# Scans of a recurrence with two of sixteen lower bounds added by VectorE, an earlier first result, and zero products in the tail

## The chip, the cores and the metric

The program runs on the 8 cores of one Trainium2 chip. Every core computes two of the sixteen batches, alone, with the same instructions. The metric is the time of one execution in device microseconds (us), that of the slowest core; the median of several executions is compared.

## The reference

Two layers act on x (16 batches of 128 tokens, 128 wide). The first is a graph attention of four iterations, added to x. The second is a clipped state-space recurrence; only its end matters here. Cut to that:

```
xn = layernorm(silu(conv(x @ W_in.T)))            # 256 channels
Bm, Cm, dt = split(xn @ W_xproj.T, 3)             # 16 states each
Ad = 1 - tanh(A_log) * (tanh(dt @ W_dt.T + b_dt) * 0.01)
h  = clip(h * Ad[t] + Bd[t] x xn[t], -10, 10)     # step t, 16 states x 256 channels
y  = Cm[t] . h + D * xn
out = x + (y * silu(gate)) @ W_out.T
```

## The kernel before

All data of a core stays on the chip; matmuls are float32 (two passes each) except the bound products, which are bfloat16. Semaphores join five instruction streams written out by hand, one per engine, so the order on an engine is that of the source.

The recurrence is turned into a clip of running sums. Divided by the product of the decays, the state is a running sum of inputs held between a time-dependent upper bound and a lower bound. With the running sum S and the bound c(t) = 10 / product, the kernel computes V(t) = min(max(V(t-1), low(t)), high(t)), where high = S + c and low = S - c. The output needs only V, weighted by Cm and summed over the states, and a linear part that is added elsewhere.

The work is cut into 16 units, 8 per batch. A unit has 4 groups of 128 rows (16 states x 8 channels) by 128 time steps: a tile of 128 x 512. A unit u goes through these steps:

- E: the outer product of inputs and channels, on ScalarE, GpSimd or VectorE (`outer`, `outer_states`).
- `upper(u)` on TensorE: four products E x TRI give the running sums in a PSUM bank (four banks take turns), and one bfloat16 product of `bound_sel` and Y3 adds c to the bank. It signals `hi_product`.
- `upper(u)` on ScalarE copies the bank to HI: the upper bound, 128 x 512. It signals `hi_ready`.
- `lower(u)` on TensorE waits for that copy, then a second bfloat16 product adds -2c to the bank, which then holds the lower bound. It signals `lo_product`.
- `scan(u)` on VectorE: four scans of 128 x 128, the lower bound from PSUM and the upper one from HI, into V. It signals `v_ready`.
- `weigh(u)` on GpSimd multiplies V by CR (the rows of Cm) into HI; for unit 15 VectorE does it (`weighted`). It signals `q_ready`.
- `collect(u)` on TensorE: four products sum over the states and place the channels.

Four units make half a batch's y. Then VectorE's `gate(b, c)` makes Z, TensorE's `project_out(b, c)` multiplies it by W_out, and after both halves VectorE's `result(b)` adds x into OUT, which SyncE stores. Batch 0 is units 0 to 7, batch 1 units 8 to 15.

On TensorE a table `side` places the other work between the units: `upper(u)`, `lower(u - 1)`, then what `side[u]` holds. In the tail, behind `upper(15)`, come `collect(11)`, `lower(15)`, the collects of 12 to 14, half of the last projection, `collect(15)` and the other half. `stay_warm(n, where)` issues n bfloat16 products of the zero tile `idle`, 512 columns each, into a bank that nobody reads; the kernel before uses it only at the start.

Of the kernel before, what the change touches and what calls it, by code (L numbers as in the profile page):

```python
# [48 lines left out]
MAGIC = 1597463007.0  # L49
ROOT_STEPS = 3  # L50
NV = 6
WARM = (8, 6, 2, 1, 4, 4)
ACT_RUNS = ((5, 8), (12, 16))
NBANKS = 4
# [29 lines left out]
def build_program(nc, xT, adj, w128, mask, rows, ind, bits, small, w16, out):  # L84
    with ExitStack() as ctx:
        def sb(name, shape, dt=F32):
            return ctx.enter_context(nc.sbuf_tensor(name, shape, dt))
# [104 lines left out]
        TRI = sb("TRI", [P, B, S])  # L192
        MT = sb("MT", [P, B, S])
        CR = sb("CR", [P, B, S])
        E = sb("E", [P, UNITS, GU * P])
        HI = sb("HI", [P, UNITS, GU * S])
        V = sb("V", [P, NV, GU * S])
# [9 lines left out]
        def row(name, a=0, b=None):  # L207
# [18 lines left out]
            th_ready tha_ready a_ready ia_ready ia_turned inv_ready p1_ready rest_ready p2_ready y3_ready  # L226
            y3_blank
            inv_turned at_ready bt_ready ct_ready bc_turned bc_kept mt_product mt_ready cr_product cr_ready xd_ready xq_ready
            e_dve_ready e_pool_ready e_act_ready hi_product hi_ready lo_product v_ready q_ready q_last_ready y_product z_ready
            out_product out_ready out_stored  # L230
            """.split()}
        block = ctx.enter_context(nc.Block())
# [6 lines left out]
        def cols(b):  # L239
            return slice(b * S, (b + 1) * S)  # L240
# [38 lines left out]
        def scan_bank(u):  # L279

            return bank[(u + 2) % NBANKS]

        def outer(e, u, first=0, groups=GU):

# [31 lines left out]
        def _(pe):  # L316
            def mm(o, a, b, start=True, stop=True, **k):
                return nc.tensor.matmul(o, a, b, start=start, stop=stop, **k)  # L318
# [261 lines left out]

            def lower(u):

                pe.wait_ge(s["hi_ready"], u + 1)
                mm(scan_bank(u), *bounds(u, 1), False, True, skip_group_check=True).then_inc(s["lo_product"], 1)

            def y_half(b, c):
# [2 lines left out]
            def collect(u):  # L589

                b, c, j = u // UPB, u % UPB // GU, u % GU
                if u < UNITS - 1:
                    pe.wait_ge(s["q_ready"], u + 1)
                else:
                    pe.wait_ge(s["q_last_ready"], 1)
                for g in range(GU):
                    x = mm(y_half(b, c)[32 * g:32 * g + 32, :], w("sel", 32 * j, 32 * j + 32),
                           HI[:, u, g * S:(g + 1) * S], False, j == GU - 1)
                if j == GU - 1:
                    x.then_inc(s["y_product"], 1)  # L600

            def collects(a, b):

                for u in range(a, b):
                    collect(u)

            def skip_part(b):

                pe.wait_ge(s["xd_ready"], b + 1)
                pe.wait_ge(s["mt_ready"], b + 1)  # L610
                pe.wait_ge(s["cr_ready"], b + 1)
                for c in range(OC):
                    mm(y_half(b, c), XD[:, b, c * P:(c + 1) * P], ident, True, False)

# [5 lines left out]
            def weights_everywhere(b):  # L620

                pe.wait_ge(s["bc_kept"], b + 1)
                mm(bank[6 + b][:, 256:256 + S], onehot, BCR[:, b, S:2 * S]).then_inc(s["cr_product"], 1)

            def linear_part(b):
# [8 lines left out]
            def project_out(b, c):  # L634

                pe.wait_ge(s["z_ready"], OC * b + c + 1)
                x = mm(bank[4 + b][:, S:2 * S], w("wout", c * D, (c + 1) * D), Z[:, b, c * S:(c + 1) * S], c == 0, c == OC - 1)
                if c == OC - 1:
                    x.then_inc(s["out_product"], 1)
# [27 lines left out]
                    3: lambda: turn_products(1), 5: lambda: (skip_part(0), add_linear(0)),  # L667
                    7: lambda: (rows_of_bc(1), collects(0, 3)),
                    8: lambda: (weights_everywhere(1), linear_part(1), collect(3)), 9: lambda: (skip_part(1), add_linear(1)),
                    11: lambda: collects(4, 8), 13: lambda: [project_out(0, c) for c in range(OC)], 14: lambda: collects(8, 11), 15: lambda: collect(11)}  # L670
            for u in range(UNITS):
                upper(u)
                if u >= 2:
                    lower(u - 1)
                if u in side:
                    side[u]()
            lower(UNITS - 1)
            collects(12, UNITS - 1)
            project_out(B - 1, 0)
            collect(UNITS - 1)  # L680
            project_out(B - 1, 1)
# [2 lines left out]
        def _(v):  # L684
# [282 lines left out]

            def scan(u):

                v.wait_ge(s["lo_product"], u + 1)  # L970
                if u >= NV:
                    v.wait_ge(s["q_ready"], u - NV + 1)
                for g in range(GU):
                    x = nc.vector.tensor_tensor_scan(V[:, u % NV, cols(g)], scan_bank(u)[:, cols(g)], HI[:, u, cols(g)], 0.0, ALU.max, ALU.min)  # L974
                x.then_inc(s["v_ready"], 1)

            v.wait_ge(s["rows_loaded"], 16)
# [54 lines left out]
            for u in range(UPB + 1, UNITS):  # L1032
                scan(u)
                if u == UPB + 3:
                    gate(0, 1)
                if u == UNITS - 2:
                    result(0)
                    gate(B - 1, 0)
            v.wait_ge(s["v_ready"], UNITS)
# [6 lines left out]
        def _(act):  # L1046
# [106 lines left out]

            def keep_weights(b):
                act.wait_ge(s["cr_product"], b + 1)
                a_(CR[:, b, :], bank[6 + b][:, 256:256 + S], ACT.Copy).then_inc(s["cr_ready"], 1)

            def upper(u):
# [53 lines left out]
            upper(10)  # L1212
            outer_states(1, 12, 4)
            for u in range(11, UNITS):
                upper(u)

        @block.gpsimd
        def _(pool):
# [194 lines left out]
```

## Time and profile before

| | us |
|---|---|
| three runs | 94.32, 94.40, 94.46 |
| profiled execution, its own time | 94.53 |
| span of its slowest core (core 3) | 92.8 |
| outside the span | 1.73 |

| engine | busy us | share of the span |
|---|---|---|
| TensorE (PE) | 83.5 | 90% |
| VectorE (DVE) | 65.9 | 71% |
| GpSimd (POOL) | 47.1 | 51% |
| ScalarE (ACT) | 41.0 | 44% |

The shares are means over stages with different limits: the attention layer takes about half of the span, the units of the recurrence run from about 53 us on. Times of the trace are microseconds from the start of the span. The granted clock is a share of TensorE's full 2.4 GHz; 0.50 is 1.2 GHz. A matmul's row shows its modelled end, so the spacing of starts is the better measure of what a matmul takes from TensorE.

### The profile page before, as it was taken

To read this page: it belongs to the slowest core of one execution; us is meant where nothing else is said; L and a number is where in the kernel's file an instruction comes from. 1 tells how busy PE (TensorE), PEld (TensorE's weight loads), DVE (VectorE), ACT (ScalarE), POOL (GpSimd) and SP (SyncE) were. 2 spreads that over 40 slices of the span, in tenths; PEclk is the share of its full clock that TensorE was granted. 3 is DMA by queue.
4 is the path that set the end of the run, shared out by engine and by line. 5 is a ranking of instruction groups with operands and counts; after the bars stand their busy time and mean duration, and the time that the engine had idled before them with its cause. 6 is when DMAs were issued, how large, how long until landed. Compare 5 with 4: busy or idle time off the path is not lost.

```text
span 92.8 us, 1990 instructions; the slowest of 8 cores (90.8 to 92.8 us)
## 1 busy us (share of the span) xinstructions
PE 83.5 (90%) x689; PEld 63.4 (68%) x689; DVE 65.9 (71%) x221; ACT 41.0 (44%) x127; POOL 47.1 (51%) x76
## 2 busy tenths in 40 slices
PE   5999998999995999999989879899999999999370
PEld 2447796877875779686877658769877778875130
DVE  4020559776878788687277899989899975975931
ACT  6002325524434343432553697888567663422000
POOL 3000105999997000000023199999999959485500
PEclk9999999999999999999999999999999999999965
DMA  1998198820000000000000000000000000000000
GB/s 45 195 200 238 57 200 272 238 81 4 0 0 0 7 0 0 4 0 0 0 7 0 0 0 4 4 0 0 7 0 0 0 0 7 0 0 0 28 0 28
DMA packets 2091, 3.77 MB, mean 41 GB/s; under 512 B 257, under 2 KB 1298, under 8 KB 2082
## 3 DMA queue, kind: packets, MB, share of 16 engines
q1 hardware_dynamic: 1648, 3.29, 13.8%
q10 hardware_dynamic: 434, 0.36, 1.9%
q8 instruction: 5, 0.08, 0.4%
q14 instruction: 4, 0.03, 0.1%
HBM read 3.52 MB, written 0.13 MB: 39 GB/s over the span
## 4 chain that ended last, share of the span: by engine, by line
PE 55%; POOL 17%; DVE 14%; issue 11%; ACT 0%; POOLq 0%; DVEq 0%
PE banks L318 54%; POOL HI L293 7%; POOL E L288 6%; DVE V L974 3%; DVE ES L776 2%; POOL XQ L1256 2%; POOL XD L1262 2%; DVE L L692 1%; DVE L L689 1%; PE banks L420 1%; DVE HI L293 1%; DVE Z L692 1%; DVE WXG L689 1%; DVE EL L692 1%; POOL root L1274 1%
## 5 line engine op out<-in xcount | busy, mean ns | idle before, releaser
L974 DVE TENSOR_TENSOR_SCAN V<-banks,HI 128x128 f32<-128x128 f32 x64 | 21.6, 399 | 3.9 <-PE banks L318 3.9
L293 POOL TENSOR_TENSOR HI<-V,CR 128x512 f32<-128x512 f32 x15 | 19.6, 1310 | 4.4 <-DVE V L974 4.4
L318 PE MATMUL banks<-TRI,E 128*128 128x128 f32 x128 | 17.7, 281 | 0.2 <-DVE E L288 0.2
L318 PEld LDWEIGHTS banks<-TRI,E 128*128 128x128 f32 x128 | 15.9, 191 | 2.0 <-issue 1.1
L1048 ACT ACTIVATE HI<-banks 128x512 f32<-128x512 f32 x16 | 9.5, 594 | 11.1 <-PE banks L318 10.9
L1267 POOL TENSOR_TENSOR root<-root_of,consts 128x1 f32<-128x1 f32 x2 | 1.3, 652 | 18.5 <-DVE root_of L689 18.5
L318 PE MATMUL banks<-Y,BITS 128*128 128x512 bf16 x32 | 9.9, 380 | 0.7 <-ACT HI L1048 0.6
L1048 ACT ACTIVATE E<-XN,BT 128x96 f32<-128x96 f32 (+1 forms) x32 | 10.0, 377 | 0.0
L318 PE MATMUL banks<-XC,W 128*128 128x128 f32 x44 | 9.3, 293 | 0.0
L318 PE MATMUL banks<-idle 128*128 128x512 bf16 x21 | 8.1, 531 | 1.0 <-DVE idle L694 1.0
L776 DVE TENSOR_REDUCE ES<-banks 128x128 f32<-128x512 f32 x8 | 5.5, 690 | 2.7 <-PE banks L318 2.7
L288 POOL TENSOR_TENSOR E<-XN,BT 128x512 f32<-128x512 f32 x6 | 6.3, 1066 | 2.0 <-DVE E L288 2.0
L318 PEld LDWEIGHTS banks<-XC,W 128*128 128x128 f32 x44 | 6.7, 190 | 0.6 <-DVE WXC L692 0.2
L318 PE MATMUL banks<-HI,W 128*32 128x128 f32 x128 | 5.4, 287 | 1.6 <-POOL HI L293 1.4
L1048 ACT ACTIVATE U<-banks 128x128 f32<-128x128 f32 x8 | 2.2, 278 | 8.2 <-PE banks L318 8.2
L318 PEld LDWEIGHTS banks<-HI,W 128*32 128x32 f32 x128 | 3.1, 111 | 3.9 <-POOL HI L293 1.9
L318 PEld LDWEIGHTS banks<-idle 128*128 128x128 bf16 x21 | 2.6, 138 | 4.3 <-issue 3.1
L1227 POOL CAST IDENT<-BITS 128x128 f32<-128x128 bf16 x1 | 0.3, 290 | 8.9 <-DMA BITS<-bits 8.9
L1048 ACT ACTIVATE EX<-EL,nmax 128x128 f32<-128x128 f32 x8 | 3.2, 400 | 3.5 <-DVE nmax L785 3.5
L318 PE MATMUL banks<-R,L 8*128 8x128 f32 x64 | 4.0, 321 | 0.7 <-DVE L L689 0.2
L1048 ACT ACTIVATE PR<-EX,rsum 128x128 f32<-128x128 f32 x8 | 3.2, 402 | 3.1 <-DVE rsum L789 3.1
L318 PE MATMUL banks<-PP,AREP 128*104 128x128 f32 x16 | 3.5, 302 | 0.9 <-DVE PP L692 0.9
(175 smaller groups left out, 174.0 us busy)
## 6 DMA issues: line engine op xcount, KB each, us to landing
ROWS<-rows SPq DMA_DIRECT2D x1, 912.0 KB, 6.8
W<-w SPq DMA_DIRECT2D x2, 256.0 KB, 4.2
W<-w SPq DMA_DIRECT2D x1, 512.0 KB, 7.9
W<-w SPq DMA_DIRECT2D x2, 192.0 KB, 6.5
W<-w SPq DMA_DIRECT2D x1, 320.0 KB, 6.9
W<-w SPq DMA_DIRECT2D x1, 288.0 KB, 3.5
XT<-xT ACTq DMA_DIRECT2D x1, 128.0 KB, 4.2
ADJ<-adj ACTq DMA_DIRECT2D x1, 128.0 KB, 5.0
```

The costliest lines, as they stand in the source:

```text
L288: return e.tensor_tensor(E[:, u, first * P:(first + groups) * P].rearrange("p (g n c) -> p g n c", n=NST, c=CG), x4, b4, ALU.mult)
L293: return e.tensor_tensor(HI[:, u, :].rearrange("p (g t) -> p g t", g=GU), V[:, u % NV, :].rearrange("p (g t) -> p g t", g=GU), CR[:, u // ...
L318: return nc.tensor.matmul(o, a, b, start=start, stop=stop, **k)
L420: nc.tensor.transpose(bank[U_BANK[n % B]][:, TP], PR[:, n, :], ident).then_inc(s["p_turned"], 1)
L689: return nc.vector.tensor_scalar(o, a, s1, s2, op0) if op1 is None else nc.vector.tensor_scalar(o, a, s1, s2, op0, op1)
L692: return nc.vector.scalar_tensor_tensor(out=o, in0=a, scalar=sc, in1=b, op0=op0, op1=op1)
L776: nc.vector.tensor_reduce(ES[:, n, :], banks[:, 0:TYPES, cols(n % B)].rearrange("p k j -> p j k"), AX.X, ALU.max).then_inc(s["es_ready"], 1)
L974: x = nc.vector.tensor_tensor_scan(V[:, u % NV, cols(g)], scan_bank(u)[:, cols(g)], HI[:, u, cols(g)], 0.0, ALU.max, ALU.min)
L1048: return nc.scalar.activation(o, i, f, bias=bias, scale=scale, **k)
L1256: nc.gpsimd.tensor_copy(XQ[:, b, c * P:(c + 1) * P].rearrange("p (g j q) -> p j g q", j=GU, q=CG), XN[:, b, c * P:(c + 1) * P].rearrange(" ...
L1262: tt(XD[:, b, :], XQ[:, b, :], row("dskip"), ALU.mult).then_inc(s["xd_ready"], 1)
L1267: tt(root[:, 0, b:b + 1], root_of[:, 0, b:b + 1], consts[:, 3:4], ALU.pow).then_inc(s["norm_root"], 1)
```

## The change

Units 11 and 13 (`LOWS`) lose their ScalarE copy and their lower product. The bank of such a unit stays the upper bound; VectorE adds WIDTH to it (128 time steps, the same for all four groups of the unit) and writes the sum, the lower bound, to HI. The scan takes its two bounds from the swapped places. WIDTH is -2c for batch 1, made once by a new product of 128 columns in `weights_everywhere(1)`, and kept by a new ScalarE copy in `keep_weights(1)`.

Three things move. `result(0)` and `gate(1, 0)` on VectorE go from behind scan 14 to behind scan 13. `collect(11)` on TensorE goes from behind `upper(15)` to ahead of it. Between `collect(13)` and `collect(14)` TensorE runs four zero products.

```
+LOWS = (11, 13)
+        WIDTH = sb("WIDTH", [P, S])
+        def bounded_by_pe(u):
+            return len([x for x in range(u + 1) if x not in LOWS])
...
             def lower(u):
-                pe.wait_ge(s["hi_ready"], u + 1)
+                pe.wait_ge(s["hi_ready"], bounded_by_pe(u))
...
             def skip_part(b):
                 pe.wait_ge(s["cr_ready"], b + 1)
+                if b == B - 1:
+                    pe.wait_ge(s["bound_kept"], 1)
...
             def weights_everywhere(b):
                 pe.wait_ge(s["bc_kept"], b + 1)
+                if b == B - 1:
+                    mm(bank[6 + b][:, 0:S], bound_sel[:, 1, :], Y3[:, b, :])
                 mm(bank[6 + b][:, 256:256 + S], onehot, BCR[:, b, S:2 * S]).then_inc(s["cr_product"], 1)
...
-  14: lambda: collects(8, 11), 15: lambda: collect(11)}
+  14: lambda: collects(8, 12)}
             for u in range(UNITS):
                 upper(u)
-                if u >= 2:
+                if u >= 2 and u - 1 not in LOWS:
                     lower(u - 1)
...
             lower(UNITS - 1)
-            collects(12, UNITS - 1)
+            collects(12, UNITS - 2)
+            stay_warm(4, 2)
+            collect(UNITS - 2)
             project_out(B - 1, 0)
...
             def scan(u):
-                v.wait_ge(s["lo_product"], u + 1)
+                if u in LOWS:
+                    v.wait_ge(s["hi_product"], u + 1)
+                    v.wait_ge(s["bound_kept"], 1)
+                    tt(HI[:, u, :].rearrange("p (g t) -> p g t", g=GU), scan_bank(u).rearrange("p (g t) -> p g t", g=GU),
+                       WIDTH[:].rearrange("p (o t) -> p o t", o=1).broadcast_to((P, GU, S)), ALU.add).then_inc(s["low_ready"], 1)
+                    v.wait_ge(s["low_ready"], LOWS.index(u) + 1)
+                else:
+                    v.wait_ge(s["lo_product"], bounded_by_pe(u))
                 if u >= NV:
                     v.wait_ge(s["q_ready"], u - NV + 1)
                 for g in range(GU):
-                    x = nc.vector.tensor_tensor_scan(V[:, u % NV, cols(g)], scan_bank(u)[:, cols(g)], HI[:, u, cols(g)], 0.0, ALU.max, ALU.min)
+                    low, high = (HI[:, u, :], scan_bank(u)) if u in LOWS else (scan_bank(u), HI[:, u, :])
+                    x = nc.vector.tensor_tensor_scan(V[:, u % NV, cols(g)], low[:, cols(g)], high[:, cols(g)], 0.0, ALU.max, ALU.min)
                 x.then_inc(s["v_ready"], 1)
...
-                if u == UNITS - 2:
+                if u == UNITS - 3:
                     result(0)
                     gate(B - 1, 0)
...
             def keep_weights(b):
                 act.wait_ge(s["cr_product"], b + 1)
+                if b == B - 1:
+                    a_(WIDTH[:], bank[6 + b][:, 0:S], ACT.Copy).then_inc(s["bound_kept"], 1)
...
             for u in range(11, UNITS):
-                upper(u)
+                if u not in LOWS:
+                    upper(u)
```

VectorE from the first gate of batch 0 to its last instruction, before. A group of four V rows is one scan of a unit; Z is a gate, OUT a result, HI<-V,CR the weighting of unit 15.

```order
L692 SCALAR_TENSOR_TENSOR Z<-banks,GATE 128x128
L974 SCALAR_TENSOR_TENSOR V<-banks,HI 128x128 x12
L692 SCALAR_TENSOR_TENSOR Z<-banks,GATE 128x128
L974 SCALAR_TENSOR_TENSOR V<-banks,HI 128x128 x12
L686 TENSOR_TENSOR OUT<-banks,X 128x128
L692 SCALAR_TENSOR_TENSOR Z<-banks,GATE 128x128
L974 SCALAR_TENSOR_TENSOR V<-banks,HI 128x128 x4
L293 TENSOR_TENSOR HI<-V,CR 128x512
```

The same stretch of VectorE in the changed kernel.

```order
L704 SCALAR_TENSOR_TENSOR Z<-banks,GATE 128x128
L994 SCALAR_TENSOR_TENSOR V<-banks,HI 128x128 x8
L698 TENSOR_TENSOR HI<-banks,WIDTH 128x512
L994 SCALAR_TENSOR_TENSOR V<-HI,banks 128x128 x4
L704 SCALAR_TENSOR_TENSOR Z<-banks,GATE 128x128
L994 SCALAR_TENSOR_TENSOR V<-banks,HI 128x128 x4
L698 TENSOR_TENSOR HI<-banks,WIDTH 128x512
L994 SCALAR_TENSOR_TENSOR V<-HI,banks 128x128 x4
L698 TENSOR_TENSOR OUT<-banks,X 128x128
L704 SCALAR_TENSOR_TENSOR Z<-banks,GATE 128x128
L994 SCALAR_TENSOR_TENSOR V<-banks,HI 128x128 x8
L299 TENSOR_TENSOR HI<-V,CR 128x512
```

An addition now stands ahead of the scans of 11 and 13, and the result and the gate stand ahead of scan 14, with scans 14 and 15 side by side behind them.

TensorE from `upper(12)` to the collects in the tail, before. TRI,E is the running sums of a unit, Y,BITS a bound product (of two in a row, the first is the upper bound of this unit and the second the lower bound of the one before), HI,W a collect (four rows a unit), Z,W a projection.

```order
L318 MATMUL banks<-TRI,E 128x128 x4
L318 MATMUL banks<-Y,BITS 128x512 x2
L318 MATMUL banks<-TRI,E 128x128 x4
L318 MATMUL banks<-Y,BITS 128x512 x2
L318 MATMUL banks<-Z,W 128x128 x2
L318 MATMUL banks<-TRI,E 128x128 x4
L318 MATMUL banks<-Y,BITS 128x512 x2
L318 MATMUL banks<-HI,W 32x128 x12
L318 MATMUL banks<-TRI,E 128x128 x4
L318 MATMUL banks<-Y,BITS 128x512 x2
L318 MATMUL banks<-HI,W 32x128 x4
L318 MATMUL banks<-Y,BITS 128x512
```

The same stretch in the changed kernel, to the zero products.

```order
L324 MATMUL banks<-TRI,E 128x128 x4
L324 MATMUL banks<-Y,BITS 128x512
L324 MATMUL banks<-TRI,E 128x128 x4
L324 MATMUL banks<-Y,BITS 128x512 x2
L324 MATMUL banks<-Z,W 128x128 x2
L324 MATMUL banks<-TRI,E 128x128 x4
L324 MATMUL banks<-Y,BITS 128x512
L324 MATMUL banks<-HI,W 32x128 x16
L324 MATMUL banks<-TRI,E 128x128 x4
L324 MATMUL banks<-Y,BITS 128x512 x3
L324 MATMUL banks<-HI,W 32x128 x8
L324 MATMUL banks<-idle 128x512 x4
```

Behind `upper(12)` and `upper(14)` one bound product is left of two; `collect(11)` has moved ahead of `upper(15)`, so that the lower products of 14 and 15 follow its upper bound directly.

## Rows read from the trace of the kernel before

**Rows 1.** Chain of waits, in order of time: start, length, engine and line.

```profile
71.85 0.74 POOL XD L1262
...
72.63 6.35 PE banks L318 x70
...
80.61 4.14 PE banks L318 x46
...
86.14 0.18 DVE OUT L686
...
86.52 1.29 DVE V L974 x4
```

**Rows 2.** Timeline of TensorE, core 3: start, length, instruction, passes, idle time before.

```profile
78.37 0.59 PE L318 MATMUL banks<-Y,BITS 128*128 128x512 bf16 x2
78.80 1.05 PE L318 MATMUL banks<-TRI,E 128*128 128x128 f32 x8
79.69 0.59 PE L318 MATMUL banks<-Y,BITS 128*128 128x512 bf16 x2
80.13 0.97 PE L318 MATMUL banks<-Z,W 128*128 128x128 f32 x4
80.93 1.06 PE L318 MATMUL banks<-TRI,E 128*128 128x128 f32 x8
...
82.35 0.86 PE L318 MATMUL banks<-HI,W 128*32 128x128 f32 x24
83.14 1.16 PE L318 MATMUL banks<-TRI,E 128*128 128x128 f32 x8
...
85.21 0.39 PE L318 MATMUL banks<-Y,BITS 128*128 128x512 bf16 x1
```

**Rows 3.** Timeline of VectorE, core 3.

```profile
68.78 1.73 DVE L288 TENSOR_TENSOR E<-XN,BT 128x512 f32<-128x512 f32 x1
...
75.15 2.69 DVE L974 TENSOR_TENSOR_SCAN V<-banks,HI 128x128 f32<-128x128 f32 x8 [0.57 <-PE banks L318]
79.00 1.37 DVE L974 TENSOR_TENSOR_SCAN V<-banks,HI 128x128 f32<-128x128 f32 x4 [1.16 <-PE banks L318]
...
84.77 1.37 DVE L974 TENSOR_TENSOR_SCAN V<-banks,HI 128x128 f32<-128x128 f32 x4 [0.95 <-PE banks L318]
...
87.83 0.69 DVE L293 TENSOR_TENSOR HI<-V,CR 128x512 f32<-128x512 f32 x1
```

**Rows 4.** VectorE's groups by form: busy us, mean ns, idle before.

```profile
L686 DVE TENSOR_TENSOR MT<-banks,TRI 128x128 f32<-128x128 f32 x2 | 0.5, 266 | 0.0
...
L692 DVE SCALAR_TENSOR_TENSOR XS<-TH,banks 128x256 f32<-128x256 f32 x2 | 0.8, 412 | 1.2 <-ACT TH L1048 1.2
```

**Rows 5.** Timeline of ScalarE, core 3, around the kept weights.

```profile
70.44 0.28 ACT L1048 ACTIVATE CR<-banks 128x128 f32<-128x128 f32 x1
...
72.33 0.60 ACT L1048 ACTIVATE HI<-banks 128x512 f32<-128x512 f32 x1 [0.74 <-PE banks L318]
```

**Rows 6.** Timeline of GpSimd, core 3: the weighting of unit 14.

```profile
86.28 1.26 POOL L293 TENSOR_TENSOR HI<-V,CR 128x512 f32<-128x512 f32 x1 [1.05 <-DVE V L974]
```

**Rows 7.** Timeline of TensorE, core 3, the tail.

```profile
87.60 0.43 PE L318 MATMUL banks<-HI,W 128*32 128x128 f32 x8 [1.43 <-POOL HI L293]
...
88.57 0.66 PE L318 MATMUL banks<-HI,W 128*32 128x128 f32 x8
89.64 0.80 PE L318 MATMUL banks<-Z,W 128*128 128x128 f32 x2 [0.41 <-DVE Z L692]
```

**Rows 8.** Timeline of TensorE, core 5, the same tail.

```profile
87.15 0.43 PE L318 MATMUL banks<-HI,W 128*32 128x128 f32 x8
...
87.99 0.49 PE L318 MATMUL banks<-Z,W 128*128 128x128 f32 x2 [0.41 <-DVE Z L692]
```

**Rows 9.** Windows, core 3: length, busy by engine, granted clock, DMA.

```profile
89.00:90.00 1.00, 0.59 (x8) 0.36 (x2) 0.29 (x1) 0.00 (x0) 0.00 (x0) 0.50 0.00 0
```

**Rows 10.** Windows, core 5.

```profile
87.50:89.00 1.50, 0.56 (x6) 0.30 (x2) 0.58 (x2) 0.00 (x0) 0.00 (x0) 1.00 0.00 0
```

More of the change, by code:

```diff
@@ L228, in build_program @@
             inv_turned at_ready bt_ready ct_ready bc_turned bc_kept mt_product mt_ready cr_product cr_ready xd_ready xq_ready
-            e_dve_ready e_pool_ready e_act_ready hi_product hi_ready lo_product v_ready q_ready q_last_ready y_product z_ready
+            bound_kept low_ready e_dve_ready e_pool_ready e_act_ready hi_product hi_ready lo_product v_ready q_ready q_last_ready y_product z_ready
             out_product out_ready out_stored
@@ L669, in _ @@
                     8: lambda: (weights_everywhere(1), linear_part(1), collect(3)), 9: lambda: (skip_part(1), add_linear(1)),
-                    11: lambda: collects(4, 8), 13: lambda: [project_out(0, c) for c in range(OC)], 14: lambda: collects(8, 11), 15: lambda: collect(11)}
+                    11: lambda: collects(4, 8), 13: lambda: [project_out(0, c) for c in range(OC)], 14: lambda: collects(8, 12)}
             for u in range(UNITS):
                 upper(u)
-                if u >= 2:
+                if u >= 2 and u - 1 not in LOWS:
                     lower(u - 1)
```

## The prediction

> **What bounds the kernel now.** I read the chain of waits first, since the busy shares are means over unlike stages. From 72.63 us to the tail it runs almost wholly through TensorE, in two long pieces [rows 1]: one of 6.35 us to the lower product of unit 11, and one of 4.14 us from 80.61 to the lower product of unit 14, at 84.75. Between them it goes through VectorE: scan 11, then the second gate of batch 0. Behind 84.75 it is VectorE's: scan 14, the result and the gate of batch 0 and 1 (86.14 to 86.52, 0.38 us), scan 15, the weighting of unit 15; then the tail.
>
> VectorE's timeline says the same from the other side [rows 3]: scans 9 and 10 take 2.69 us together (1.34 each) and end at 77.84, then VectorE stands 1.16 us until lower product 11 lets scan 11 go at 79.00, and 0.95 us ahead of scan 14. So in this stage TensorE is the bound, and VectorE has time left over. TensorE's own timeline shows one stretch in which TensorE is not working but waiting [rows 2]: the projection of batch 0 takes from 80.13 to 80.93, 0.80 us for four passes, where eight passes of running sums take 78.80 to 79.69, 0.11 each, so that four are worth 0.44. The second half waits for the gate behind scan 11 until 80.61 [rows 1].
>
> Last the tail, for the clock. On core 3 `collect(15)` takes 0.66 and the last half of the projection 0.80 us [rows 7], at a granted clock of 0.50 from 89.00 on [rows 9]; on core 5 the same two take 0.43 and 0.49 [rows 8], at 1.00 up to 89.00 [rows 10]. The price of the low clock in the tail is 0.23 + 0.31 = 0.54 us.
>
> **The change part by part**, on core 3, the slowest.
>
> *Preparing WIDTH* costs nothing. The new product of 128 columns stands on TensorE near 70 us; a pass of 128 columns is worth 0.11, and at 72.63 TensorE waits for GpSimd's XD, done at 72.59 [rows 1], which hides it. ScalarE's copy is like that of CR, 0.28 us [rows 5], and ahead of its next wait for TensorE ScalarE has 0.74 us to spare. Behind the copy on ScalarE stand CR, the outer products of units 12 to 15 and the next upper bounds; they come up to 0.28 later, inside that 0.74. The new wait of `skip_part(1)` is for a copy that ends before CR's, for which it waits anyway. Without that cover it would be at most 0.28 + 0.11.
>
> *The additions.* No row shows an addition of 128 x 512 from PSUM. With one input in PSUM and one in SBUF a product of 128 columns takes 0.266 and an operation of 256 columns 0.412 us [rows 4]; the step of 0.146 for 128 columns more, taken twice more, gives 0.70. The weighting of 128 x 512 from SBUF takes 0.69 [rows 3]. The other end is the outer product of the same size that VectorE makes at 68.78, 1.73 us [rows 3], while GpSimd works. I take 0.70: the two rows with an input in PSUM stand among GpSimd's work too, and are not stretched. The wait on its own semaphore behind it I put at 0.04. That the scan takes its bounds from swapped places I cost at nothing: it reads one PSUM and one SBUF input as before.
>
> *Unit 11.* Its upper product stands ahead of lower product 10, so it is done before scan 10 ends at 77.84. Then the addition and the wait, and scan 11 goes at 77.84 + 0.74 = 78.58 in place of 79.00: 0.42 earlier. So is the gate behind it, and TensorE's second half of the projection, which by then is also reached sooner, since the lower product of 11 is gone (two bound products take 78.37 to 78.80, 0.21 each [rows 2]: TensorE reaches that half at 79.92 + 0.22 = 80.14, just ahead of the gate at 80.19). `upper(14)` starts 0.42 earlier.
>
> *Unit 13.* The lower product goes: 0.21 more. `collect(11)` now stands ahead of `upper(15)`: three collects take 82.35 to 83.14 [rows 2], so one costs 0.26. Lower product 14, and with it scan 14, comes 0.42 + 0.21 - 0.26 = 0.37 earlier, at 84.40.
>
> *VectorE has to be there.* From scan 11: 78.58, 1.34 for the scan, 0.19 for the gate, 1.34 for scan 12, 0.74 for the addition, 1.34 for scan 13, and 0.38 for the result and the gate that moved: 83.91. That is 0.49 before scan 14 may go, so the moved pair is hidden, and comes off the chain between scans 14 and 15: 0.38. What the pair waits for, the projection of batch 0 and `collect(11)`, is due by about 82.8. Lower product 15 stands at 85.21 [rows 2], 0.37 less is 84.84 and 0.39 long: it ends before scan 15 starts at 84.40 + 1.34 = 85.74. So scan 15 and the weighting behind it come 0.37 + 0.38 = 0.75 earlier. ScalarE is freed of two copies of 0.60 [rows 5], which nobody waited for last.
>
> *The zero products.* Before `collect(14)` TensorE stands 1.43 us for GpSimd's weighting of unit 14 [rows 7], which takes 1.26 [rows 6]. Four products of 0.21 fill 0.86 of it. Scan 14 ends at 85.74, and `collect(14)` follows the weighting at about 87.0; the collects before end near 85.7, the zero products by 86.6. They delay nothing. At half the clock they would take 1.7, end at 87.4, and delay `collect(15)`, due at 88.57 - 0.75 = 87.82, by some 0.2.
>
> What they may give is the clock: if it holds to the last product, 0.54. The trace has no zero products in the tail, so the bounds are 0 and 0.54. I take 0.54, for core 5 kept its clock with the same instructions [rows 10]. And on core 3 everything now comes earlier, while the fall came at some point between the collect and 89.00.
>
> The sum: 0.37 + 0.38 + 0.54 = 1.29 us. Against the profiled execution's own 94.53 that is 93.24; this execution stood 0.13 above the median of the three runs, 94.40, against which it is **93.1 us**, 1.4% faster.
>
> On the clock the Trainium skill ("TensorE: Matmul & The Clock Gate", Part 1) says that the monitor which sets the clock runs freely and isn't restarted when a kernel starts. The trace agrees: two cores with the same instructions have 0.50 and 1.00 near the end. By that rule the level of the last two products is partly luck of each execution, which is why the first rival below keeps a large chance.
>
> **The rivals.**
>
> *The clock falls all the same.* For it: core 3's clock fell behind one gap of 1.43 us [rows 7], and half a microsecond of idle TensorE is left ahead of `collect(14)`, and 0.4 at the last gate. Against it: the idle time is a third of before. Then 0.54 is lost on the slowest core: 93.6 us (93.4 if only the last half of the projection is slow). Chance 0.25.
>
> *The additions are dear, and VectorE becomes the bound: slower.* Place: ahead of scans 11 and 13, while GpSimd weighs. With a us for each, VectorE is ready for scan 14 at 82.51 + 2a. Up to a = 0.94 nothing is lost. With the clock's gain kept, the kernel is slower than before from a = 1.58 (1.31 without that gain). At 1.73, the row of 68.78, scan 15 ends 0.83 later, so 94.40 + 0.83 - 0.54 = 94.7 us (95.2 at the low clock). For it: that row has the same size and engine, and GpSimd is at work around both additions. Against it: the outer product has both inputs in SBUF. Chance 0.13, half of it over the line.
>
> The Trainium skill ("SBUF — State Buffer", Who interferes with whom) says that VectorE's instructions with two SBUF inputs contend with GpSimd's reads, and those with one at most do not. The addition has one, so by that rule this rival has no place, and 93.1 stands; the rows with an input in PSUM agree at 0.266 and 0.412.
>
> *The change does nothing.* The scans could be held by another wait, so that scan 14 stays where it is: the weighting of GpSimd, or ScalarE's copy of 14 or 15. Then only the clock or only the moved pair counts: 93.9 to 94.3. Against it: VectorE waits for TensorE, for nothing else, in all its idle time here [rows 3]. Chance 0.07.
>
> **How the numbers follow.** The forecast's own case has 0.55, between 92.6 and 93.4: if `upper(14)` is not held by the gate at all it gains 0.15 more, and if only VectorE set scan 14, 0.49 more. Range over the cases: 92.6 to 94.0, the upper end behind the clock's rival and additions of up to 1.1 us at the low clock. About 0.2%, 0.19 us, is what can be told from no change. Faster: 0.55 + 0.25 + 0.05 + 0.04 = 0.89; same 0.04; slower 0.07.
>
> **What would show it.** VectorE: an addition of about 0.70 ahead of scans 11 and 13, the wait of 1.16 gone, about half a microsecond of waiting ahead of scan 14, scan 15 directly behind it. TensorE: the projection of batch 0 in about 0.45 from its start to `upper(14)`, `collect(15)` in 0.43 and the last half of the projection in 0.49 on the slowest core, at a clock of 1.00. Wrong it would be by additions over 0.94, a wait of VectorE for anything but the lower products of 14, or 0.50 in the tail.

## The result, and the profile after

The changed kernel takes 93.36 us, median of 4 runs (93.27 to 93.44), against 94.36 of the kernel before in the same job: ratio 0.9894, 95% interval 0.9877 to 0.9911. Run again in another job (the first experiment) it took 93.21 against 94.50, ratio 0.9849 (0.9815 to 0.9882). By the medians the gain is 1.00 us in the first job and 1.29 in the second. Medians and ratios here leave out executions in which one die ran slower at a lower clock: one of e1 (97.33 us; with it the median is 93.62), one of e2 (95.40; 94.11) and some of the kernel before. Forecast were 93.1, within 92.6 to 94.0. The profiled execution took 93.44, with a span of 91.7 us on its slowest core, which is again core 3.

Two lines of the list of cores, the slowest and the fastest: span, and mean granted clock.

```profile
core 0: 90.1 us, clock 0.996
...
core 3: 91.7 us, clock 1.000
```

The slowest core is no longer one that lost its clock; the spread that is left is there before the recurrence begins (core 0 reaches its first gate of batch 0 at 72.97, core 3 at 74.44). Its windows near the end (length, busy time by engine, granted clock) answer to [rows 9]:

```profile
87.50:89.00 1.50, 1.09 (x16) 0.70 (x12) 0.46 (x2) 0.00 (x0) 0.00 (x0) 1.00 0.00 0
89.00:90.00 1.00, 0.25 (x2) 0.06 (x1) 0.29 (x1) 0.00 (x0) 0.00 (x0) 1.00 0.00 0
```

The chain of waits after, from the same place as in [rows 1]:

```profile
72.74 11.56 PE banks L324 x134
...
84.32 0.04 DVE V L994
...
85.80 1.30 POOLq L86
...
87.14 1.24 PE banks L324 x18
...
88.41 0.30 DVE Z L704
```

TensorE now holds it in one piece up to the lower product of 14; the way through scan 11 and the gate is gone. From scan 14 it runs on through GpSimd (the weighting of unit 14, 1.30 us) to `collect(14)` and what stands behind it on TensorE, not through scan 15 as before.

VectorE's timeline after, with the idle time before a row in brackets where it waited; it answers to [rows 3]:

```profile
75.26 2.69 DVE L994 TENSOR_TENSOR_SCAN V<-banks,HI 128x128 f32<-128x128 f32 x8 [0.57 <-PE banks L324]
77.87 0.66 DVE L698 TENSOR_TENSOR HI<-banks,WIDTH 128x512 f32<-128x512 f32 x1
78.57 1.35 DVE L994 TENSOR_TENSOR_SCAN V<-HI,banks 128x128 f32<-128x128 f32 x4
79.84 0.27 DVE L704 SCALAR_TENSOR_TENSOR Z<-banks,GATE 128x128 f32<-128x128 f32 x1
80.22 1.37 DVE L994 TENSOR_TENSOR_SCAN V<-banks,HI 128x128 f32<-128x128 f32 x4
81.51 0.66 DVE L698 TENSOR_TENSOR HI<-banks,WIDTH 128x512 f32<-128x512 f32 x1
...
84.32 2.62 DVE L994 TENSOR_TENSOR_SCAN V<-banks,HI 128x128 f32<-128x128 f32 x8 [0.39 <-PE banks L324]
86.98 0.69 DVE L299 TENSOR_TENSOR HI<-V,CR 128x512 f32<-128x512 f32 x1
```

The wait of 1.16 us ahead of scan 11 is gone, that ahead of scan 14 has shrunk from 0.95 to 0.39, and scans 14 and 15 are one row. The 0.63 us that VectorE stood ahead of scan 13 before are gone too. Scan 12 does not follow the gate directly: the gate ends at 80.11, scan 12 starts at 80.22.

TensorE's timeline after, for [rows 2] and [rows 7]:

```profile
80.02 0.62 PE L324 MATMUL banks<-Z,W 128*128 128x128 f32 x4
80.48 1.06 PE L324 MATMUL banks<-TRI,E 128*128 128x128 f32 x8
...
85.65 1.04 PE L324 MATMUL banks<-idle 128*128 128x512 bf16 x4
87.14 0.43 PE L324 MATMUL banks<-HI,W 128*32 128x128 f32 x8 [0.46 <-POOL HI L299]
87.50 0.49 PE L324 MATMUL banks<-Z,W 128*128 128x128 f32 x2
87.92 0.43 PE L324 MATMUL banks<-HI,W 128*32 128x128 f32 x8
88.76 0.49 PE L324 MATMUL banks<-Z,W 128*128 128x128 f32 x2 [0.41 <-DVE Z L704]
```

The projection of batch 0 takes 0.46 us in place of 0.80, the wait ahead of `collect(14)` 0.46 in place of 1.43, and `collect(15)` and the last half of the projection 0.43 and 0.49, as on core 5 before [rows 8].

### The profile page after: what moved, and what is told of

The parts are those of the page before. It is cut to its first block, busy times and chain, and to the rows that moved or that the text cites. A ratio compares the mean times of both kernels' runs of the same rounds, so it can differ in the third digit from the quotient of the medians.

```text
span 91.7 us, 2000 instructions; the slowest of 8 cores (90.1 to 91.7 us)
## 1 busy us (share of the span) xinstructions
PE 83.2 (91%) x692; PEld 63.5 (69%) x692; DVE 67.1 (73%) x223; ACT 40.1 (44%) x126; POOL 47.1 (51%) x76
## 4 chain that ended last, share of the span: by engine, by line
PE 51%; POOL 24%; issue 12%; DVE 8%; POOLq 2%; ACT 0%
PE banks L324 50%; POOL HI L299 7%; POOL E L294 6%; POOL HI L1264 2%; POOL XQ L1279 2%; POOL left_bias L1254 2%; POOL XD L1285 2%; DVE L L704 2%; DVE ES L788 2%; POOLq L86 1%; POOL HI L1267 1%; POOL HI L1266 1%; DVE V L994 1%; POOL right_bias L1256 1%; DVE WXG L701 1%
## 5 line engine op out<-in xcount | busy, mean ns | idle before, releaser
L994 DVE TENSOR_TENSOR_SCAN V<-banks,HI 128x128 f32<-128x128 f32 x56 | 18.8, 398 | 1.6 <-PE banks L324 1.5
L1068 ACT ACTIVATE HI<-banks 128x512 f32<-128x512 f32 x14 | 8.3, 595 | 11.4 <-PE banks L324 11.2
L324 PE MATMUL banks<-Y,BITS 128*128 128x512 bf16 (+1 forms) x31 | 9.5, 375 | 1.1 <-ACT HI L1068 1.1
L324 PE MATMUL banks<-idle 128*128 128x512 bf16 x25 | 9.2, 514 | 1.0 <-DVE idle L706 1.0
L324 PE MATMUL banks<-HI,W 128*32 128x128 f32 x128 | 4.9, 278 | 0.5 <-POOL HI L299 0.5
L324 PEld LDWEIGHTS banks<-Y,BITS 128*128 128x128 bf16 x31 | 3.1, 99 | 2.1 <-ACT HI L1068 1.8
```

Of the source, the lines that this page charges most:

```text
L994: x = nc.vector.tensor_tensor_scan(V[:, u % NV, cols(g)], low[:, cols(g)], high[:, cols(g)], 0.0, ALU.max, ALU.min)
L1068: return nc.scalar.activation(o, i, f, bias=bias, scale=scale, **k)
```

## The experiments

My theory was the sum of the prediction: TensorE sets scans 11 and 14, the pair of result and gate was on VectorE's chain between scans 14 and 15, and the zero products hold the clock. The rivals: the whole gain is in the tail; the clock would hold without zero products, as everything ends sooner; VectorE's room is a matter of luck and of what GpSimd does beside it.

The end of an execution depends also on how soon each core gets going. In the kernel before, six zero products near the start take 2.45 us on core 3 (from 4.65 on) and 1.46 on core 5 (from 4.27 on). Behind them core 5 is 1.38 us ahead, and at the first gate of batch 0 1.42 (72.91 against 74.33). I take this for a clock that came up later on core 3; the granted clock that is recorded there is 1.00 on both cores, so it is inferred from the lengths. So beside the medians stands a stretch that leaves this out: on the profiled core, the slowest, from the start of the first gate of batch 0 (just ahead of scan 9) to the start of the last result. It comes from one execution each; the two of the changed kernel agree to 0.02.

| kernel | median us | ratio to before, 95% | first gate | last result | stretch us |
|---|---|---|---|---|---|
| before | 94.4 to 94.5 | | 74.33 | 90.47 | 16.14 |
| changed | 93.36 | 0.9894 (0.9877, 0.9911) | 74.44 | 89.28 | 14.84 |
| e0 changed, again | 93.21 | 0.9849 (0.9815, 0.9882) | 74.21 | 89.07 | 14.86 |
| e1 no zero products | 93.54 | 0.9893 (0.9860, 0.9926) | 74.37 | 89.54 | 15.17 |
| e2 before + zero products | 94.07 | 0.9961 (0.9946, 0.9976) | 74.32 | 89.93 | 15.61 |
| e3 result late | 93.56 | 0.9892 (0.9859, 0.9924) | 74.37 | 89.42 | 15.05 |
| e4 no additions | 94.16 | 0.9961 (0.9946, 0.9975) | 74.21 | 89.85 | 15.64 |
| e5 unit 11 alone | 93.49 | 0.9898 (0.9884, 0.9913) | 74.40 | 89.48 | 15.08 |
| e6 unit 13 alone | 93.83 | 0.9925 (0.9911, 0.9940) | 74.41 | 89.83 | 15.42 |
| e7 additions from SBUF | 93.41 | 0.9892 (0.9875, 0.9908) | 74.12 | 89.04 | 14.92 |
| e8 lower 14 first | 92.99 | 0.9841 (0.9799, 0.9883) | 74.48 | 88.93 | 14.45 |
| e9 units 9, 11, 13 | 92.87 | 0.9823 (0.9806, 0.9841) | 74.50 | 88.88 | 14.38 |
| e10 additions twice | 93.72 | 0.9925 (0.9909, 0.9941) | 74.20 | 89.65 | 15.45 |
| e11 e8, three zero products | 92.65 | 0.9808 (0.9792, 0.9824) | 74.14 | 88.53 | 14.39 |

Medians of one job share the runs of before: e0, e1, e3 and e8; e2, e4, e5 and e7; e6, e9, e10 and e11.

**e0, the changed kernel again.**

> The changed kernel once more, unchanged, as the base of its neighbours. Both theories: 93.4 us against 94.4 of before, ratio 0.989. Its slowest core should show about 1.00 of the clock up to the last product, additions of 0.66 us, scan 15 directly behind scan 14.

Measured: 93.21, 0.15 under the first job, and a stretch that agrees to 0.02. The ratios of the two jobs lie 0.0045 apart. Part of that is one execution of the kernel before, 95.38 us, which counts in the second job's ratio; the medians there give about 0.986. A few tenths of a microsecond between jobs are within what so few executions can tell.

**e1, without the zero products.**

```
-            stay_warm(4, 2)
```

> The changed kernel without the four zero products. My theory (the zero products hold the clock): TensorE stands about 1.4 us ahead of collect 14 again, most cores fall to 0.50 of the clock before their last product, and the slowest core loses 0.3 to 0.54 us: 93.7 to 93.9. The rival (the earlier tail is over before the clock falls, so the zero products add nothing): 93.4, as with them.

Measured: 93.54, 0.33 over e0 of the same job; 0.31 in the stretch. That is the lower end of the loss that I expected, and the intervals of e1 and e0 overlap a little. The clock decides: it had fallen by the start of the last product on seven of the eight cores, so the rival is out. TensorE's last two rows on the slowest core, core 4:

```profile
87.86 0.42 PE L324 MATMUL banks<-HI,W 128*32 128x128 f32 x8
88.70 0.80 PE L324 MATMUL banks<-Z,W 128*128 128x128 f32 x2 [0.42 <-DVE Z L703]
```

and the windows of that core and of core 0, which ends 0.8 us sooner, at 91.1:

```profile
core 0: us, PE busy (x) PEld busy (x) DVE busy (x) ACT busy (x) POOL busy (x), PEclk, DMA share, GB/s
...
86.00:87.50 1.50, 1.50 (x18) 0.72 (x16) 0.41 (x1) 0.00 (x0) 0.00 (x0) 0.60 0.00 0
...
core 4: us, PE busy (x) PEld busy (x) DVE busy (x) ACT busy (x) POOL busy (x), PEclk, DMA share, GB/s
...
87.50:89.00 1.50, 1.08 (x13) 0.70 (x12) 0.41 (x2) 0.00 (x0) 0.00 (x0) 0.90 0.00 0
```

On core 0 the clock falls soon after 86 (0.60 in the window): `collect(14)` still takes 0.42 us, but `collect(15)` takes 0.66 and the last half of the projection 0.79. That core started early and has time. On the core that ends last the clock falls only behind `collect(15)`, at about 88.7 by its share in the window, so that the last half of the projection alone is slow. In the kernel before, on core 3, it fell at about 88.6:

```profile
87.50:89.00 1.50, 1.27 (x18) 0.66 (x18) 0.98 (x2) 0.00 (x0) 0.05 (x1) 0.87 0.01 2
```

So on these two cores the fall comes at about the same distance from the start, while `collect(15)` starts at 87.86 in place of 88.57: with the units' part in place less is left behind the fall. What sets its moment no run shows.

**e2, the kernel before with the zero products alone.**

```
-            collects(12, UNITS - 1)
+            collects(12, UNITS - 2)
+            stay_warm(4, 2)
+            collect(UNITS - 2)
```

> The kernel before with nothing but the four zero products between collects 13 and 14. My theory: they fill 0.9 of the 1.4 us of waiting ahead of collect 14, the clock holds, the slowest core's collect 15 takes 0.43 and its last half of the projection 0.49 us: 0.54 less, 93.8. The rival (the clock falls all the same, or the zero products delay collect 14): 94.3 to 94.5.

Measured: 94.07 against 94.44 of before, 0.37 less; 0.53 in the stretch. TensorE's last two rows on the slowest core:

```profile
88.57 0.42 PE L318 MATMUL banks<-HI,W 128*32 128x128 f32 x8
89.41 0.49 PE L318 MATMUL banks<-Z,W 128*128 128x128 f32 x2 [0.41 <-DVE Z L694]
```

The products give what was forecast on a core like that of the profile. The median gained less, and is 0.27 over the 93.8 that I expected. I put that down to other cores becoming the last: in the kernel before, a core that started still later had its clock fall later too, and so lost less. The 0.16 between the two figures is argued, not shown.

**e3, the result and the gate back behind scan 14.**

```
-                if u == UNITS - 3:
+                if u == UNITS - 2:
```

> The changed kernel with the result and the gate back behind scan 14. My theory: the wait of VectorE ahead of scan 14 grows from 0.39 to about 0.8 us, scan 14 starts where it did, scan 15 is 0.38 us later, and so is the end: 93.7 to 93.8. The rival (scan 15 is held by its lower product, so the pair is hidden in either place): 93.4.

Measured: 93.56, 0.35 over e0; 0.21 in the stretch. VectorE:

```profile
84.25 1.36 DVE L994 TENSOR_TENSOR_SCAN V<-banks,HI 128x128 f32<-128x128 f32 x4 [0.77 <-PE banks L324]
85.54 0.26 DVE L698 TENSOR_TENSOR OUT<-banks,X 128x128 f32<-128x128 f32 x1
...
85.92 1.35 DVE L994 TENSOR_TENSOR_SCAN V<-banks,HI 128x128 f32<-128x128 f32 x4
87.31 0.69 DVE L299 TENSOR_TENSOR HI<-V,CR 128x512 f32<-128x512 f32 x1
```

The time is below the 93.7 to 93.8 that I expected. The wait ahead of scan 14 is 0.77, as expected, and from scan 9 to the weighting of unit 15 it is 12.11 us (75.20 to 87.31) in place of 11.72 (75.26 to 86.98): 0.39 later. Not all of that reaches the end. In the changed kernel the weighting ends at 87.67 and `collect(15)` starts at 87.92 only, behind `collect(14)` and half of the projection, which wait for GpSimd. So the pair's place is worth 0.39 on VectorE and some 0.2 at the end.

**e4, no unit by addition.**

```
-LOWS = (11, 13)
+LOWS = ()
```

> The changed kernel with no unit's lower bound added by VectorE: the two moves, the zero products and the kept width remain. My theory (the units' part is worth 0.37 to 0.6 us): scan 14 is set by TensorE, with collect 11 ahead of it 0.26 later than in the kernel before, the moved pair gives 0.38 back, the clock 0.54: 93.7 to 93.8. The rival (the whole gain is in the tail): 93.4.

Measured: 94.16, where e2 took 94.07; stretches 15.64 and 15.61. So the two moves bring nothing without the additions, where I had expected 93.7 to 93.8: the wait ahead of scan 14 is 0.78 us long

```profile
84.88 2.62 DVE L994 TENSOR_TENSOR_SCAN V<-banks,HI 128x128 f32<-128x128 f32 x8 [0.78 <-PE banks L324]
```

and from scan 9 (75.04) to scan 14 it is 9.84 us in place of 9.62, for `collect(11)` now stands ahead of it. The weighting of unit 15 is still 0.19 sooner behind scan 9 (12.49 us in place of 12.68), but `collect(15)` is not (13.44 in place of 13.42): it waits behind `collect(14)`, as in e3. Against e4 the units' part is worth 15.64 - 14.84 = 0.80. The rival that puts the whole gain in the tail is out.

**e5 and e6, one unit alone.**

```
-LOWS = (11, 13)
+LOWS = (11,)          # e5; (13,) in e6
```

> The changed kernel with the addition for unit 11 alone. My theory (for unit 13 only TensorE's lower product counts, 0.21 us): scan 14 is 0.2 later than in the changed kernel, VectorE waits for it 0.7 longer: 93.5 to 93.6. The rival (the stretch behind scan 11 has room on TensorE, as it waits for VectorE there): 93.4.

> The changed kernel with the addition for unit 13 alone. My theory: scan 11 waits 1.16 us for its lower product again, the gate behind it and with it TensorE's second half of the projection of batch 0 come 0.4 later, and so does all behind: 93.7 to 93.8. The rival (one addition frees TensorE as well as two, since only the number of bound products counts): 93.4 to 93.5, as with unit 11 alone.

Measured: 93.49 and 93.83; stretches 15.08 and 15.42. So unit 13 is worth 0.22 (from 15.64 without unit 11) or 0.24 (from 15.08 with it), and unit 11 0.56 or 0.58: the two add up. Scan 11 in e6 waits as in the kernel before, and scan 14 in e5 as long as in e4:

```profile
79.09 1.37 DVE L994 TENSOR_TENSOR_SCAN V<-banks,HI 128x128 f32<-128x128 f32 x4 [1.17 <-PE banks L324]
```

```profile
84.50 2.62 DVE L994 TENSOR_TENSOR_SCAN V<-banks,HI 128x128 f32<-128x128 f32 x8 [0.78 <-PE banks L324]
```

By the medians alone e5 is hardly told from the first job's changed kernel; the waits tell it. The wait ahead of scan 14 in e5 is 0.39 longer than in the changed kernel, not 0.7, as VectorE also waits 0.42 us for lower product 13.

**e7, additions with both inputs in SBUF.**

```
-                    v.wait_ge(s["hi_product"], u + 1)
+                    v.wait_ge(s["hi_ready"], u + 1)
-                    tt(HI[:, u, :]..., scan_bank(u)..., WIDTH..., ALU.add)
+                    tt(LO[:, LOWS.index(u), :]..., HI[:, u, :]..., WIDTH..., ALU.add)
```

> The changed kernel with both inputs of the two additions in SBUF: ScalarE copies the upper bounds of 11 and 13 again, VectorE adds the width to the copy and writes a tile of its own. My theory (an addition with one input in PSUM isn't stretched by GpSimd's work, one with both in SBUF is, like the outer product of 1.73 us): additions of 1.0 to 1.7 us, or GpSimd's weightings stretched beside them, VectorE ready for scan 14 later than TensorE, 93.6 to 94.2. The rival (size alone sets the addition): 0.69 us each and 93.4.

Measured: 93.41, stretch 14.92. VectorE's additions, and GpSimd's weightings beside them:

```profile
77.56 0.73 DVE L699 TENSOR_TENSOR LO<-HI,WIDTH 128x512 f32<-128x512 f32 x1
...
81.19 0.67 DVE L699 TENSOR_TENSOR LO<-HI,WIDTH 128x512 f32<-128x512 f32 x1
```

```profile
76.46 2.96 POOL L300 TENSOR_TENSOR HI<-V,CR 128x512 f32<-128x512 f32 x2 [0.85 <-DVE V L995]
...
81.42 1.57 POOL L300 TENSOR_TENSOR HI<-V,CR 128x512 f32<-128x512 f32 x1 [0.34 <-DVE V L995]
```

The additions are hardly longer than from PSUM. It is GpSimd that is stretched: 2.96 for two weightings (1.27 and 1.64), and 1.57 for one, where the changed kernel has these rows:

```profile
76.77 2.59 POOL L299 TENSOR_TENSOR HI<-V,CR 128x512 f32<-128x512 f32 x2 [0.85 <-DVE V L994]
...
81.73 1.28 POOL L299 TENSOR_TENSOR HI<-V,CR 128x512 f32<-128x512 f32 x1 [0.41 <-DVE V L994]
```

That is 0.37 and 0.29 more, at a place where the weightings have that much room. Half of my expectation held: there is contention with two inputs in SBUF. The half about VectorE and the time fell, and the time is the rival's. ScalarE's two copies are back in e7 and the gain stays, so it does not come from their removal.

What I overlooked is the order. The weighting that runs when the first addition starts keeps its 1.27 us; the next one, and the one that starts 0.23 us behind the second addition, are stretched. The outer product of 1.73 us [rows 3] fits: GpSimd began 0.09 us ahead of it and kept its 1.27 us. So does the next stretch of the kernel before, on GpSimd and on VectorE:

```profile
68.69 1.27 POOL L293 TENSOR_TENSOR HI<-V,CR 128x512 f32<-128x512 f32 x1
...
71.85 0.73 POOL L1262 TENSOR_TENSOR XD<-XQ,ROWS 128x256 f32<-128x256 f32 x1
72.53 1.72 POOL L293 TENSOR_TENSOR HI<-V,CR 128x512 f32<-128x512 f32 x1
```

```profile
71.89 1.23 DVE L288 TENSOR_TENSOR E<-XN,BT 128x512 f32<-128x512 f32 x1
```

In all of them the instruction that started second is the longer one, by about the time that the first still had to run, less some 0.15 us (estimated from these rows, with 0.69 and 1.27 us as the lengths alone). For the outer product of 68.78 that is 69.96 - 68.78 - 0.15 + 0.69 = 1.72. No run changes the order on purpose.

**e8, lower product 14 ahead of unit 15.**

```
             for u in range(UNITS):
+                if u == UNITS - 1:
+                    lower(u - 1)
                 upper(u)
-                if u >= 2 and u - 1 not in LOWS:
+                if 2 <= u < UNITS - 1 and u - 1 not in LOWS:
                     lower(u - 1)
```

> The changed kernel with lower product 14 ahead of the running sums of unit 15 in place of behind their upper bound. My theory (TensorE sets scan 14, through the order of its queue): ScalarE's copy of 14 is long done when TensorE gets there, scan 14 is set by VectorE, 0.35 to 0.4 us earlier; lower product 15 comes 0.2 later and is just in time for scan 15; the end is 0.25 to 0.4 us earlier: 93.0 to 93.1. The rival (VectorE and TensorE are both at their limit in this stretch, so that the 0.2 us of TensorE come back at scan 15): 93.3 to 93.4.

Measured: 92.99, 0.22 under e0 with wide intervals; 0.39 less in the stretch. VectorE has no wait ahead of scan 14 any more:

```profile
83.90 2.82 DVE L996 TENSOR_TENSOR_SCAN V<-banks,HI 128x128 f32<-128x128 f32 x8
```

Scan 14 comes 8.59 us behind scan 9 (75.31) in place of 9.06. Scans 14 and 15 take 0.20 longer together, as lower product 15 is later now; the end is sooner all the same. So in the changed kernel TensorE set scan 14, through the order of its queue and not through its work.

**e11, the same with three zero products.**

```
-            stay_warm(4, 2)
+            stay_warm(3, 2)
```

> The kernel with lower product 14 ahead of unit 15, and three zero products in place of four. With four, the last of them ends at about the time when GpSimd's weighting of unit 14 does, and collect 14 starts 0.2 late. My theory: with three the collect is 0.1 to 0.2 earlier, collect 15 follows the weighting of unit 15 at once, and the clock still holds: 92.9. The rival (three don't hold the clock on all cores): 93.2 to 93.4.

Measured: 92.65, ratio 0.9808, the best of all; clock 0.999 to 1.000 on all cores of the profiled execution. Both kernels' zero products and `collect(14)`, first e8's:

```profile
85.83 1.04 PE L324 MATMUL banks<-idle 128*128 128x512 bf16 x4
86.80 0.43 PE L324 MATMUL banks<-HI,W 128*32 128x128 f32 x8
```

```profile
85.49 0.82 PE L324 MATMUL banks<-idle 128*128 128x512 bf16 x3
86.39 0.42 PE L324 MATMUL banks<-HI,W 128*32 128x128 f32 x8
```

From scan 9 to `collect(14)` it is 11.49 and 11.42 us: 0.07 of gain, less than the 0.1 to 0.2 that I expected, though the median is below the 92.9. The intervals of e8 and e11 overlap, so that three against four isn't settled by time; most of the 0.34 between their medians is not in the stretch (0.06). Against the changed kernel e11 stands clear of the first job's interval (0.9877 to 0.9911) and overlaps that of e0 by 0.0009; the stretch, 14.39 against 14.84 and 14.86, says that it is the quicker one.

**e9, unit 9 as well** (on e11).

```
-LOWS = (11, 13)
+LOWS = (9, 11, 13)
...
-            upper(9)          # ScalarE's copy of unit 9
```

> Units 9, 11 and 13 by VectorE, lower product 14 ahead of unit 15's running sums, three zero products. My theory (VectorE stands 0.57 us ahead of scan 9, so that an addition of 0.66 costs it 0.1, while TensorE is 0.21 us ahead from there on and the last waits of VectorE, 0.1 ahead of scan 12 and 0.15 ahead of scan 15, go): 0.1 to 0.25 less than with two units, 92.7 to 92.9. The rival (VectorE is full from scan 10 on, what TensorE gains is not asked for, and the addition shows in full): 93.0 to 93.1.

Measured: 92.87, stretch 14.38, against 92.65 and 14.39 of e11. The median is where I expected it, but for another reason, the reorder and the three zero products; unit 9 adds nothing that these runs show, and the rival's full cost isn't there either. The wait ahead of scan 9 is spent on the addition, scan 12 follows its gate, and what is won comes back ahead of scan 15:

```profile
85.36 1.37 DVE L996 TENSOR_TENSOR_SCAN V<-banks,HI 128x128 f32<-128x128 f32 x4 [0.31 <-PE banks L324]
```

**e10, each addition made twice.**

```
+                    tt(SPARE[:, LOWS.index(u), :]..., scan_bank(u)..., WIDTH..., ALU.add)
                     tt(HI[:, u, :]..., scan_bank(u)..., WIDTH..., ALU.add)
```

> The changed kernel with each addition made twice, the first time into a spare tile: 0.6 us more for VectorE ahead of scans 11 and 13. My theory (VectorE has some 0.4 us to spare ahead of scan 14, and then is the bound): the wait ahead of scan 14 is gone, scan 14 starts 0.8 to 0.9 us later, 94.1 to 94.3, most of the gain lost. The rival (TensorE is the bound here whatever VectorE does, so another 0.6 us twice costs less than half of itself): 93.4 to 93.7.

Measured: 93.72, stretch 15.45, 0.61 longer than the changed kernel's.

```profile
82.23 0.68 DVE L699 TENSOR_TENSOR HI<-banks,WIDTH 128x512 f32<-128x512 f32 x1
...
84.68 2.63 DVE L997 TENSOR_TENSOR_SCAN V<-banks,HI 128x128 f32<-128x128 f32 x8
```

VectorE waits nowhere from the first addition to the weighting: it is the bound, as I said. The size was off: the second additions cost 0.58 each (77.63 to 78.21), VectorE had 0.11 to give ahead of scan 12 and 0.39 ahead of scan 14, so 1.16 - 0.50 = 0.66 was due, not 0.8 to 0.9. The time, 93.72, misses my 94.1 to 94.3 and sits at the edge of the rival's range; the missing wait decides against the rival.

## Why the prediction was right

The forecast of 93.1 was 0.26 under the first median and 0.11 under the second; the sum of 1.29 us compares with 1.30 in the stretch of the profile. The causes are those that were forecast, but two terms of the sum were off by 0.19 us each and cancelled, so that the close agreement is partly luck:

- *Preparing WIDTH costs nothing.* No experiment takes it out alone; e4, which has it, ends as e2 does, which has not. In the trace ScalarE's two copies take 0.28 and 0.27 us, and TensorE's `skip_part(1)` starts behind GpSimd's XD as before.
- *The additions*, forecast 0.70: 0.66 each, and 0.04 for the wait behind.
- *Unit 11*, forecast 0.42: scan 11 starts 3.31 us behind scan 9 (75.26 to 78.57) in place of 3.85, so 0.54 sooner. The addition starts 0.08 before the scan's row ends, as VectorE's rows without a wait between them do, and is a little shorter. So the gate no longer holds the projection at all: `upper(14)` comes 5.22 us behind scan 9 (75.26 to 80.48) in place of 5.78, 0.56 sooner. The prediction had priced this case at 0.15 more and left it out of the sum. At the end unit 11 is worth 0.56 to 0.58 (e5, e6).
- *Unit 13 and `collect(11)`*, forecast 0.21 - 0.26: 0.22 to 0.24 for the unit (e5, e6), and 0.22 lost ahead of scan 14 for the collect (e4). From `upper(14)` to scan 14 it is 3.84 us in both kernels. So scan 14 comes 0.56 sooner in place of 0.37.
- *VectorE is there*: forecast 0.49 of wait ahead of scan 14, measured 0.39, and 0.11 ahead of scan 12 that I did not see.
- *The moved pair*, forecast 0.38: right on VectorE (0.39, e3), but at the end 0.21. This step failed: "scan 15 and the weighting behind it come 0.37 + 0.38 = 0.75 earlier" was taken to reach `collect(15)` whole. But GpSimd's weighting of 14, then `collect(14)` and half of the projection stand ahead of `collect(15)` on TensorE. In the kernel before, `collect(14)` starts 2.83 us behind scan 14 (84.77 to 87.60), as GpSimd starts 1.51 behind the scan's start [rows 6]. The prediction added 1.34 and 1.26 and wrote 87.0, where its own scan 14 at 84.40 gives 87.23. From `collect(14)` to the end of half the projection it is 0.78 more, so `collect(15)` was due at 88.01, not at 87.82. Before the change VectorE came only 0.19 behind that chain (88.57 against 87.60 + 0.78 = 88.38), and the pair could win no more than that. In the changed kernel the weighting of unit 15 came 0.96 sooner behind scan 9 (12.68 us to 11.72), `collect(15)` 0.76 (13.42 to 12.66): 0.56 of scan 14 and 0.20 of the pair. By its own rows the sum should have been 0.37 + 0.19 + 0.54 = 1.10; the 0.19 that scan 14 came sooner than forecast made up for it.
- *The clock*, forecast 0.54: 0.53 for the zero products in the kernel before (e2), 0.31 to 0.33 in the changed one (e1). The missing part isn't lost: without them the earlier tail alone would have kept the clock for `collect(15)` on the core that ends last. In medians they are 0.37 and 0.33.

Of the rivals, the falling clock did not come about with the zero products in place: 1.00 on the slowest core; without them it did (e1). That the change does nothing is out: scan 14 came 0.56 sooner, still waiting for TensorE, and without the additions 0.22 later than before (e4). The dear additions did not come either; e10 shows the mechanism, at 1.24 us an addition, in the stretch still 0.69 us faster than before. With a = 0.70 + 0.58 the prediction's formula, 82.51 + 2a against 84.40, gives 0.67 of delay, where 0.61 was measured. The Trainium skill's rule that was cited against it ("SBUF — State Buffer", Who interferes with whom), that two inputs in SBUF contend with GpSimd's reads and one does not, agrees with e7: beside an addition with one input in SBUF GpSimd's weighting takes 1.28 us, beside one with two 1.57.

## What to carry to other kernels

Where one engine's queue holds another's next step, look at the order before the work: here 0.8 us came from two products that VectorE could replace in time it spent waiting, and another 0.4 from putting one product ahead of five others (e8). A saving on one engine's chain is worth only what the next chain behind it leaves: write down the second-latest arrival at each joint of the tail, not the latest alone (here it left 0.19 of the pair's 0.38). A few idle products are cheap cover for a clock where their engine waits anyway, but count what each delays.

## What the runs showed of the hardware that was not expected

- Where VectorE has both inputs in SBUF and GpSimd works beside it, the one that starts second pays. In e7 the additions take 0.67 and 0.73 us against 0.66, and the weightings that start behind them 0.29 to 0.37 more than 1.27; in the kernel before, an outer product that starts 0.09 us behind a weighting takes 1.73 us, and the weighting 1.27.
- Three zero products in a gap kept the granted clock at 0.999 or more on every core of the profiled execution; with a gap of 1.43 us and none, in the kernel before, it fell near the end, at moments that differ by core: on core 3 as `collect(15)` began, at about 88.6 (0.50 from 89.00 on [rows 9]), on core 5 only behind the last product (1.00 up to 89.00 [rows 10], 0.60 from there to 90.00).
- A wait on VectorE's own semaphore is not free: a row behind it starts 0.04 us after the end of the one before (78.53 to 78.57), a row without starts 0.08 before it (77.95 to 77.87). In e10 the same addition is followed after 0.58 us by a row without such a wait (77.63 to 78.21), and after 0.72 by one with it (78.21 to 78.93).
